# Second layer of a two-layer transformer: Silu in one ScalarE pass, one VectorE multiply from PSUM, exponentials in two groups a run

## Chip, cores and metric

The kernel runs on one core of one Trainium2 chip. The metric is the device time of one execution in microseconds (us); the median of a few runs stands for a kernel. A trace of one profiled execution is read beside it.

## What is computed

Two transformer layers work on 8192 tokens of width 128, in fp32. Each layer adds an attention and an expert layer, both computed from the same normalised input. The change touches the second layer only. Its attention is linear attention with random features; its expert layer runs two cycles over the tokens, each with a router that picks two of six experts, six expert networks and two shared networks:

```python
xn = _layernorm(x)
x = x + _L1_attn_ref(xn, ...) + _L1_ffn_ref(xn, ...)
# attention: 16 heads of 8, 64 features each
comb = einsum('bhnd,md->bhnm', dn, proj) - norm_sq
feat = exp(comb - max(comb)) / sqrt(m) + EPS
# expert network, for each of 6 experts and 2 shared parts
h = x @ Wup + bup
h = silu(h @ Wg + bg) * h
eo = h @ Wdown + bdown
# then: weights from softmax over the chosen two, y = rms_norm(residual + z) * norm_w
```

## The kernel before

`second_block` handles the second layer. The 64 tiles of 128 tokens are taken in 16 groups of four tiles (512 tokens). A **run** is one cycle of the expert layer on one group, and half of the group's attention: 32 runs in all. Four runs (two groups, two cycles each) make one turn of a hardware loop. A run has eight **slots**, one for each step x: steps 0 and 1 are the shared networks, steps 2 to 7 the experts.

Each engine executes its own list in order, written out slot by slot in a function `slot` for that engine; `over_runs` calls them so that a window runs from slot 5 of one run to slot 4 of the next. Engines meet through semaphores only; a wait holds everything behind it on its engine.

For step x before the change:

- TensorE makes the gate product (`gate`, three passes, into one of two PSUM banks `ps_g`) and the up product (`up`, into the single bank `ps_u`). The gate weights are multiplied by the up weights beforehand, so that both products start from x. `product` (lines 134 to 136) is three fp32r matmuls of 512 columns.
- ScalarE makes `th` = tanh of half the gate value (line 1702) and `h` = up value plus bias (Identity, line 1697). The latter frees `ps_u`, and TensorE's next up product waits for it (`h_ready`, line 1895).
- VectorE makes `gh` = (gate + bias) * h (line 1549) and `h2` = (th + 1) * gh (line 1554). The factor 0.5 that is left over is in the down weights, halved once by GpSimd (lines 1367, 1368).
- TensorE multiplies `h2` by the down weights two slots later (`down_step`, line 1904), into the single bank `ps_d`; VectorE adds the four tiles to the sum with the router's weights (`gather`, line 1570).

Around these steps the attention's work of the same run is spread over the slots. In slots 0, 1, 2 and 4 TensorE makes one feature product at the slot's end (`comb`, eight matmuls into the one pair of banks `ps_c`; it waits until the pair was read, `c_read`). VectorE takes the maxima and subtracts them (`feature`, lines 1585 and 1587, last in the same slot), ScalarE takes the exponentials (`exp`, lines 1708 and, for keys, an addition at 1711) in slots 1, 2, 3 and 5. In slots 3 and 6 TensorE transposes q's features into `ps_c` (`turn_q`, line 1830; it waits for the exponential), and ScalarE copies them out (`q_turned`, line 1717), which frees `ps_c`. In slot 5 follow `key_values` and the next group's `values`, in slot 6 `turn_key_values` (line 1857) and the next run's router logits (line 1808), in slot 7 `attend` (line 1865). In slot 0 VectorE divides the attention's result (`normalise`, lines 1609 to 1613) after `turn_attended` (line 1873).

On VectorE the next run's router (lines 1526 to 1532, small dependent instructions) stands first in slot 7; its Tanh on ScalarE (line 1734) comes after the attention's copy; the end of the routing stands first in slot 0. Then come, in each slot, the step's two multiplies and the sum.

Of the kernel before, what the change touches and what calls it, by code (L numbers as in the profile page):

```python
# [21 lines left out]
ALU = mybir.AluOpType  # L22
# [1183 lines left out]
def second_block(nc, core, out_dram, slots_out):  # L1206
# [14 lines left out]
    with ExitStack() as ctx:  # L1221
# [9 lines left out]
        SET_DVE, SET_POOL = 14, 13  # L1231
# [14 lines left out]
        half_b = sb("s_half_b", [P, STEPS])  # L1246
        h = sb("s_h", [P, 2, N])
        th = sb("s_th", [P, 2, N])
        gh = sb("s_gh", [P, 2, N])
        h2 = sb("s_h2", [P, 2, N])  # L1250
        acc = sb("s_acc", [P, 2, GROUP, P])
        down = sb("s_down", [P, STEPS - 1, P])
# [42 lines left out]
        up_made, h_ready, gate_made, th_ready = sem("s_up_made"), sem("s_h_ready"), sem("s_gate_made"), sem("s_th_ready")  # L1295
        h2_ready, down_made, acc_step = sem("s_h2_ready"), sem("s_down_made"), sem("s_acc_step")
        gh_ready = sem("s_gh_ready")
# [27 lines left out]
        def step(x):  # L1325
            if x < NS:
                return (weights("s_up")[:, x, :], field(core, "s_up_b")[:, x:x + 1], field(core, "s_gw"),
                        field(core, "s_gw_b"), E1)
            e = x - NS
            return up_w[:, e, :], field(core, "up_b")[:, e:e + 1], gw_w[:, e, :], field(core, "gw_b")[:, e:e + 1], e  # L1330
# [34 lines left out]
        def _(pool):  # L1365
            c = Chain(pool, set_pool)
            c.step(pool.tensor_scalar(down[:, 0:E1, :], weights("down"), 0.5, None, ALU.mult))
            c.step(pool.tensor_scalar(down[:, E1, :], field(core, "s_down"), 0.5, None, ALU.mult))
# [107 lines left out]
        def _(dve):  # L1476
# [24 lines left out]
            c.link(dve.tensor_scalar(half_b[:, :], gate_b[:, :], 0.5, None, ALU.mult))  # L1501
# [43 lines left out]
            def silu(r, x):  # L1545

                dve.wait_ge(gate_made, 8 * r.b + x + 1 + BASE)
                dve.wait_ge(h_ready, 8 * r.b + x + 1 + BASE)
                dve.scalar_tensor_tensor(gh[:, x % 2], ps_g[x % 2][:, :], gate_b[:, x:x + 1], h[:, x % 2],  # L1549
                                         ALU.add, ALU.mult).then_inc(gh_ready, 1)  # L1550
                dve.wait_ge(gh_ready, 8 * r.b + x + 1 + BASE)
                dve.wait_ge(th_ready, 8 * r.b + x + 1 + BASE)
                dve.wait_ge(down_made, 8 * r.b + x - 1 + BASE)
                dve.scalar_tensor_tensor(h2[:, x % 2], th[:, x % 2], 1.0, gh[:, x % 2],  # L1554
                                         ALU.add, ALU.mult).then_inc(h2_ready, 1)
# [92 lines left out]
            def slot(k, prev, run, nxt, far):  # L1648
                if k == 7 and nxt:
                    router(nxt)  # L1650
                if k == 0 and run:
                    routed(run)
                r, x = behind(k, 1, prev, run)
                if r:
                    silu(r, x)
                r, x = behind(k, 2, prev, run)
                if r and x >= NS - 1:
                    gather(r, x)
                if k == 0 and prev:
                    normalise(prev)  # L1660
                if k == 3 and prev:
                    finish(prev)
                    rms_norm(prev)
                if nxt and nxt.cyc == 0:
                    if k == 1:
                        moments(nxt)
                    if k == 3:
                        norm(nxt)
                if k == 5 and nxt:
                    values(nxt)  # L1670
                if k == 6:
                    kv_mask(run)
                    if nxt:
                        logits(nxt)
                if run and k in (0, 1, 2, 4):
                    feature(run, {0: 0, 1: 1, 2: 2, 4: 3}[k])
# [4 lines left out]
        def _(act):  # L1681
# [12 lines left out]
            def up(r, x):  # L1694
                act.wait_ge(up_made, 8 * r.b + x + 1 + BASE)
                act.wait_ge(gh_ready, 8 * r.b + x - 1 + BASE)
                act.activation(h[:, x % 2], ps_u[:, :], ACT.Identity, bias=step(x)[1]).then_inc(h_ready, 1)  # L1697

            def tanh(r, x):
                act.wait_ge(gate_made, 8 * r.b + x + 1 + BASE)  # L1700
                act.wait_ge(h2_ready, 8 * r.b + x - 1 + BASE)
                act.activation(th[:, x % 2], ps_g[x % 2][:, :], ACT.Tanh, bias=half_b[:, x:x + 1],  # L1702
                               scale=0.5).then_inc(th_ready, 1)
# [32 lines left out]
            def slot(k, prev, run, nxt, far):  # L1736
                if run:
                    tanh(run, k)
                    up(run, k)
                if k == 1 and prev:  # L1740
                    move(prev, AT, att[:, :, :].rearrange("p t n -> p (t n)"), ps_n[:, 0:256])
                if run:
# [6 lines left out]
                    if k in (1, 2, 3, 5):  # L1749
                        exp(run, {1: 0, 2: 1, 3: 2, 5: 3}[k])  # L1750
# [15 lines left out]
        def _(pe):  # L1766
# [119 lines left out]
            def gate(r, x):  # L1886
                pe.wait_ge(gh_ready, 8 * r.b + x - 1 + BASE)
                pe.wait_ge(th_ready, 8 * r.b + x - 1 + BASE)
# [5 lines left out]
            def up(r, x):  # L1894
                pe.wait_ge(h_ready, 8 * r.b + x + BASE)
# [3 lines left out]
            def down_step(r, x):  # L1899
                pe.wait_ge(h2_ready, 8 * r.b + x + 1 + BASE)  # L1900
                pe.wait_ge(acc_step, SUMS * r.b + (4 * (x - NS) + 4 if x >= NS else 0) + BASE)
                for t in range(GROUP):

                    last = pe.matmul(ps_d[:, tiles(t)], h2[:, x % 2, tiles(t)],  # L1904
                                     down[:, step(x)[4], :], start=(x == 0 and t == 0) or x >= NS, stop=x >= NS,
# [18 lines left out]
            def slot(k, prev, run, nxt, far):  # L1924
# [3 lines left out]
                if r:  # L1928
                    down_step(r, x)
                    if x == NS - 1:  # L1930
                        biases(r)
                if run:
# [34 lines left out]
                if run and k in (0, 1, 2, 4):  # L1967
                    comb(run, {0: 0, 1: 1, 2: 2, 4: 3}[k])
# [122 lines left out]
```

## Time and profile before

| | |
|---|---|
| median of 3 runs | 2365.16 us (2364.24 to 2371.75) |
| profiled execution, its own time | 2366.44 us |
| its span, first to last instruction | 2364.5 us |
| TensorE busy (weight loads apart) | 2033.5 us, 86% of the span |
| VectorE busy | 1946.7 us, 82% |
| ScalarE busy | 1215.9 us, 51% |
| GpSimd busy | 668.3 us, 28% |
| mean granted clock of TensorE | 0.987 of full speed |

The shares are means over several stages; the first layer takes about the first 1066 us, and the second layer the rest. PE is TensorE, DVE VectorE, ACT ScalarE, POOL GpSimd. A timeline line gives the start and the duration in us, engine, line of the kernel, operation, the tile written and the tiles read (buffer numbers left out, so that `h2` reads `s_h`), and the time the engine waited before it with what released it. TensorE's matmuls are pipelined, so the distance from one start to the next is shorter than a duration.

### The profile page before, as it was taken

To read this page: it belongs to the slowest core of one execution; us is meant where nothing else is said; L and a number is where in the kernel's file an instruction comes from. 1 tells how busy PE (TensorE), PEld (TensorE's weight loads), DVE (VectorE), ACT (ScalarE), POOL (GpSimd) and SP (SyncE) were. 2 spreads that over 40 slices of the span, in tenths; PEclk is the share of its full clock that TensorE was granted. 3 is DMA by queue.
4 is the path that set the end of the run, shared out by engine and by line. 5 is a ranking of instruction groups with operands and counts; after the bars stand their busy time and mean duration, and the time that the engine had idled before them with its cause. 6 is when DMAs were issued, how large, how long until landed. Compare 5 with 4: busy or idle time off the path is not lost.

```text
span 2364.5 us, 48601 instructions
## 1 busy us (share of the span) xinstructions
PE 2033.5 (86%) x13758; PEld 1522.2 (64%) x13758; DVE 1946.7 (82%) x4846; ACT 1215.9 (51%) x1950; POOL 668.3 (28%) x1019
## 2 busy tenths in 40 slices
PE   6117999999999997787998988989989889899897
PEld 6104666666666664665777777767767777777776
DVE  5776888888888885346999998998999989999997
ACT  3003555655556555333554655555556555556564
POOL 3012454455544555004031121130311211202110
PEclk9999999999999999898999999999999999999999
DMA  6000111110111100560000000000000000000000
GB/s 242 0 0 25 29 29 30 29 29 27 29 29 30 29 27 19 145 162 10 1 14 8 6 10 7 6 15 2 12 9 5 11 7 6 15 2 12 8 1 10
DMA packets 74098, 64.18 MB, mean 27 GB/s; under 512 B 8208, under 2 KB 70544, under 8 KB 73648
## 3 DMA queue, kind: packets, MB, share of 16 engines
q1 hardware_dynamic: 69744, 53.35, 7.9%
q0 software_dynamic: 4160, 8.53, 1.1%
q8 instruction: 87, 1.43, 0.2%
q14 instruction: 107, 0.88, 0.1%
HBM read 24.49 MB, written 20.58 MB: 19 GB/s over the span
## 4 chain that ended last, share of the span: by engine, by line
PE 21%; DVE 21%; issue 9%; ACT 2%; DVEq 1%; POOL 0%; ACTq 0%; POOLq 0%
DVE s_acc L1570 5%; PE s_ps_d L1904 5%; DVE s_gh L1549 3%; DVE s_fmax L1585 3%; PE s_ps_c L134 3%; PE s_ps_c L136 2%; PE s_ps_c L1822 2%; PE s_ps_c L135 2%; DVE s_cur L1638 1%; PE s_ps_u L134 1%; DVE s_feat L1587 1%; PE s_ps_d L1913 1%; PE s_ps_u L136 1%; PE s_ps_u L135 1%; ACT s_feat L1708 1%
## 5 line engine op out<-in xcount | busy, mean ns | idle before, releaser
L767 DVE TENSOR_REDUCE a_mx<-a_ps_a 128x2 f32<-128x512 f32 x512 | 334.7, 684 | 74.3 <-PE a_ps_a L925 72.2
L1697 ACT ACTIVATE s_h<-s_ps_u,pack 128x512 f32<-128x512 f32 x256 | 176.0, 687 | 279.5 <-PE s_ps_u L136 279.5
L1904 PEld LDWEIGHTS s_ps_d<-s_down,s_h 128*128 128x128 f32 x2048 | 263.2, 191 | 83.4 <-DVE s_acc L1570 57.4
L1904 PE MATMUL s_ps_d<-s_down,s_h 128*128 128x128 f32 x2048 | 277.0, 278 | 38.9 <-DVE s_acc L1570 38.9
L861 ACT ACTIVATE a_ex<-a_ps_s 128x1024 f32<-128x1024 f32 x256 | 261.4, 1022 | 8.9 <-PE a_ps_s L946 8.5
L1702 ACT ACTIVATE s_th<-s_ps_g,s_half_b 128x512 f32<-128x512 f32 x256 | 174.7, 683 | 170.6 <-PE s_ps_g L136 170.1
L925 PE MATMUL a_ps_a<-a_kz,a_qs 128*128 128x512 f32 x512 | 222.5, 466 | 35.5 <-ACT a_full L855 16.7
L1570 DVE SCALAR_TENSOR_TENSOR s_acc<-s_ps_d,s_w,s_acc 128x128 f32<-128x128 f32 x768 | 215.0, 342 | 0.7 <-PE s_ps_d L1904 0.7
L946 PE MATMUL a_ps_s<-a_qm,a_kz 128*128 128x256 f32 x1024 | 209.4, 326 | 0.0
L1549 DVE SCALAR_TENSOR_TENSOR s_gh<-s_ps_g,s_gate_b,s_h 128x512 f32<-128x512 f32 x256 | 190.4, 744 | 11.9 <-issue 11.6
L646 POOL CAST a_upper<-a_full 128x256 fp32r<-128x256 f32 x256 | 114.9, 449 | 297.8 <-ACT a_full L855 213.6
L1554 DVE SCALAR_TENSOR_TENSOR s_h<-s_th,s_gh 128x512 f32<-128x512 f32 x256 | 181.8, 710 | 14.8
L1585 DVE TENSOR_REDUCE s_fmax<-s_ps_c 128x16 f32<-128x1024 f32 x128 | 156.0, 1219 | 45.7 <-PE s_ps_c L1822 45.5
L914 PE MATMUL a_ps_a<-a_xpt,pack 128*128 128x256 f32 x512 | 171.1, 418 | 10.9 <-ACT a_full L855 5.8
L925 PEld LDWEIGHTS a_ps_a<-a_kz,a_qs 128*128 128x128 f32 x512 | 97.6, 191 | 111.1 <-ACT a_full L855 63.5
L946 PEld LDWEIGHTS a_ps_s<-a_qm,a_kz 128*128 128x128 f32 x1024 | 156.6, 189 | 14.4 <-issue 2.1
L1587 DVE TENSOR_TENSOR s_feat<-s_ps_c,s_fmax 128x1024 f32<-128x1024 f32 x128 | 156.7, 1224 | 4.4
L961 PE MATMUL a_ps_o<-a_ex,a_vs 128*32 128x256 f32 x2048 | 158.9, 391 | 1.3 <-ACT a_ex L861 1.3
L1446 POOL TENSOR_SCALAR s_msq<-s_msq 128x4 f32<-128x4 f32 x32 | 6.2, 194 | 532.4 <-ACT s_sq L1761 532.4
L1708 ACT ACTIVATE s_feat<-s_feat 128x1024 f32<-128x1024 f32 x128 | 134.5, 1051 | 14.1 <-DVE s_feat L1587 14.1
L134 PE MATMUL s_ps_g<-s_x_hi,s_gate_hi 128*128 128x512 f32 x256 | 113.0, 442 | 27.6 <-DVE s_gh L1549 15.1
L855 ACT ACTIVATE a_full<-a_ps_a,a_bq,a_small 128x256 f32<-128x256 f32 x128 | 72.2, 564 | 118.4 <-DVE a_qs L754 53.1
(339 smaller groups left out, 4585.8 us busy)
## 6 DMA issues: line engine op xcount, KB each, us to landing
a_kz<-a_ks SPq DMA_DIRECT2D x256, 64.0 KB, 2.0
slots_in<-n_zero SPq DMA_DIRECT2D x8, 736.0 KB, 19.3
e_xs<-slots_in SPq DMA_DIRECT2D x23, 256.0 KB, 2.9
e_w<-pack_dram SPq DMA_DIRECT2D x46, 128.0 KB, 2.3
slots_out<-e_y SPq DMA_DIRECT2D x23, 256.0 KB, 2.5
x<-x_dram SPq DMA_DIRECT2D x8, 512.0 KB, 4.3
out_dram<-s_res SPq DMA_DIRECT2D x16, 256.0 KB, 2.3
pack<-pack_dram SPq DMA_DIRECT2D x1, 2656.0 KB, 13.8
```

The lines of the kernel that those rows point to most:

```text
L134: pe.matmul(out, lh, rh, start=start, stop=False)
L767: dve.tensor_reduce(mx[:, r.par, t, 4 * g + 2 * jp:4 * g + 2 * jp + 2], ps_a[place % 2][:, :].rearrange("p (h k) -> p h k", h=2), AX.X, AL ...
L861: act.activation(ex[:, u % 2], ps_s[u % 2][:, :].rearrange("p (j q) -> p j q", j=4), ACT.Exp).then_inc(exped, 1)
L925: pe.matmul(ps[:, :], qs[:, r.par, g, t * P:(t + 1) * P], kz[:, r.par, g, 2 * jp:2 * jp + 2, :], start=True, stop=True).then_inc(rows_made, 1)
L946: last = pe.matmul(ps_s[u % 2][:, j * SEQ:(j + 1) * SEQ], kz[:, b.par, g, j, kt * P:(kt + 1) * P], qm[:, g, :], start=True, stop=True)
L1549: dve.scalar_tensor_tensor(gh[:, x % 2], ps_g[x % 2][:, :], gate_b[:, x:x + 1], h[:, x % 2], ALU.add, ALU.mult).then_inc(gh_ready, 1)
L1554: dve.scalar_tensor_tensor(h2[:, x % 2], th[:, x % 2], 1.0, gh[:, x % 2], ALU.add, ALU.mult).then_inc(h2_ready, 1)
L1570: dve.scalar_tensor_tensor(acc[:, r.side, t, :], ps_d[:, tiles(t)], w[:, r.side, t, e:e + 1], acc[:, r.side, t, :], ALU.mult, ALU.add).the ...
L1585: dve.tensor_reduce(fmax[:, i % 2, :], ps, AX.X, ALU.max).then_inc(f_own, 1)
L1587: dve.tensor_tensor(feat[:, i].rearrange("p (h m) -> p h m", m=M), ps, fmax[:, i % 2, :].unsqueeze(2).broadcast_to([P, HEADS, M]), ALU.sub ...
L1697: act.activation(h[:, x % 2], ps_u[:, :], ACT.Identity, bias=step(x)[1]).then_inc(h_ready, 1)
L1904: last = pe.matmul(ps_d[:, tiles(t)], h2[:, x % 2, tiles(t)], down[:, step(x)[4], :], start=(x == 0 and t == 0) or x >= NS, stop=x >= NS, ...
```

## The change

ScalarE computes Silu of the gate value with its bias in one instruction into `sl`; VectorE adds the up bias and multiplies by `sl` in one instruction that reads the up bank. Tanh of the steps, Identity, `gh`, the halved weights and the halved bias go. TensorE's up product now waits for `h2_ready` of the step before. The feature product `comb` moves ahead of the up product in its slot. The four exponentials of a run are taken in slot 3 (three of them) and slot 5 (one).

```diff
+        sl = sb("s_sl", [P, 2, N])
...
                return (weights("s_up")[:, x, :], field(core, "s_up_b")[:, x:x + 1], field(core, "s_gw"),
-                        field(core, "s_gw_b"), E1)
+                        field(core, "s_gw_b"), field(core, "s_down"))
             e = x - NS
-            return up_w[:, e, :], field(core, "up_b")[:, e:e + 1], gw_w[:, e, :], field(core, "gw_b")[:, e:e + 1], e
+            return up_w[:, e, :], field(core, "up_b")[:, e:e + 1], gw_w[:, e, :], field(core, "gw_b")[:, e:e + 1], weights("down")[:, e, :]
 
...
             c = Chain(pool, set_pool)
-            c.step(pool.tensor_scalar(down[:, 0:E1, :], weights("down"), 0.5, None, ALU.mult))
-            c.step(pool.tensor_scalar(down[:, E1, :], field(core, "s_down"), 0.5, None, ALU.mult))
             c.link(pool.memset(v[:, :, :, :, :], 0.0))
...
             c.link(dve.tensor_scalar(gate_b[:, 0:NS], ps_u[:, 0:NS], field(core, "s_gw_b"), None, ALU.add))
-            c.link(dve.tensor_scalar(half_b[:, :], gate_b[:, :], 0.5, None, ALU.mult))
             assert c.n == SET_DVE, c.n
...
 
-            def silu(r, x):
-
-                dve.wait_ge(gate_made, 8 * r.b + x + 1 + BASE)
-                dve.wait_ge(h_ready, 8 * r.b + x + 1 + BASE)
-                dve.scalar_tensor_tensor(gh[:, x % 2], ps_g[x % 2][:, :], gate_b[:, x:x + 1], h[:, x % 2],
-                                         ALU.add, ALU.mult).then_inc(gh_ready, 1)
-                dve.wait_ge(gh_ready, 8 * r.b + x + 1 + BASE)
-                dve.wait_ge(th_ready, 8 * r.b + x + 1 + BASE)
+            def gated(r, x):
+
+                dve.wait_ge(sl_ready, 8 * r.b + x + 1 + BASE)
+                dve.wait_ge(up_made, 8 * r.b + x + 1 + BASE)
                 dve.wait_ge(down_made, 8 * r.b + x - 1 + BASE)
-                dve.scalar_tensor_tensor(h2[:, x % 2], th[:, x % 2], 1.0, gh[:, x % 2],
+                dve.scalar_tensor_tensor(h2[:, x % 2], ps_u[:, :], step(x)[1], sl[:, x % 2],
                                          ALU.add, ALU.mult).then_inc(h2_ready, 1)
...
                 if r:
-                    silu(r, x)
+                    gated(r, x)
                 r, x = behind(k, 2, prev, run)
...
 
-            def up(r, x):
-                act.wait_ge(up_made, 8 * r.b + x + 1 + BASE)
-                act.wait_ge(gh_ready, 8 * r.b + x - 1 + BASE)
-                act.activation(h[:, x % 2], ps_u[:, :], ACT.Identity, bias=step(x)[1]).then_inc(h_ready, 1)
-
-            def tanh(r, x):
+            def silu(r, x):
                 act.wait_ge(gate_made, 8 * r.b + x + 1 + BASE)
                 act.wait_ge(h2_ready, 8 * r.b + x - 1 + BASE)
-                act.activation(th[:, x % 2], ps_g[x % 2][:, :], ACT.Tanh, bias=half_b[:, x:x + 1],
-                               scale=0.5).then_inc(th_ready, 1)
+                act.activation(sl[:, x % 2], ps_g[x % 2][:, :], ACT.Silu, bias=gate_b[:, x:x + 1]).then_inc(sl_ready, 1)
 
...
                 if run:
-                    tanh(run, k)
-                    up(run, k)
+                    silu(run, k)
                 if k == 1 and prev:
...
                         move(run, OT, ot[:, :, :, :].rearrange("p a t n -> p (a t n)"), ps_n[:, :])
-                    if k in (1, 2, 3, 5):
-                        exp(run, {1: 0, 2: 1, 3: 2, 5: 3}[k])
+                    for i in {3: (0, 1, 2), 5: (3,)}.get(k, ()):
+                        exp(run, i)
                     if k in (3, 6):
...
             def gate(r, x):
-                pe.wait_ge(gh_ready, 8 * r.b + x - 1 + BASE)
-                pe.wait_ge(th_ready, 8 * r.b + x - 1 + BASE)
+                pe.wait_ge(sl_ready, 8 * r.b + x - 1 + BASE)
                 if x == 0:
...
             def up(r, x):
-                pe.wait_ge(h_ready, 8 * r.b + x + BASE)
+                pe.wait_ge(h2_ready, 8 * r.b + x + BASE)
                 product(pe, ps_u[:, :], (up_hi[:, x, :], up_lo[:, x, :]),
...
                     last = pe.matmul(ps_d[:, tiles(t)], h2[:, x % 2, tiles(t)],
-                                     down[:, step(x)[4], :], start=(x == 0 and t == 0) or x >= NS, stop=x >= NS,
+                                     step(x)[4], start=(x == 0 and t == 0) or x >= NS, stop=x >= NS,
                                      skip_group_check=True)
...
                         biases(r)
+                if run and k in (0, 1, 2, 4):
+                    comb(run, {0: 0, 1: 1, 2: 2, 4: 3}[k])
                 if run:
...
                     attend(run)
-                if run and k in (0, 1, 2, 4):
-                    comb(run, {0: 0, 1: 1, 2: 2, 4: 3}[k])
                 if run and k in (3, 6):
```

## Rows read from the trace of the kernel before

**Rows 1.** Busy time of each engine in one stretch of the second layer

```profile
core 0: us, PE busy (x) PEld busy (x) DVE busy (x) ACT busy (x) POOL busy (x), PEclk, DMA share, GB/s
...
1600.00:2000.00 400.00, 366.12 (x2545) 297.30 (x2543) 366.99 (x932) 227.63 (x389) 79.53 (x92) 1.00 0.03 8
```

**Rows 2.** What VectorE waited for, 1120 to 2330 us

```profile
DVE s_fmax L1585 <- PE s_ps_c L1822: 44.1, 64, 1.3
DVE s_gh L1549 <- issue: 11.6, 6, 2.1
```

**Rows 3.** ScalarE's router Tanh, line 1734: duration, first and last start

```profile
L1734 ACT ACTIVATE s_top<-s_top x32: 196/197/207, 1100.7 to 2312.8; 128x4 f32<-128x4 f32 x32
```

**Rows 4.** Groups by line: name, tiles, count | busy us, mean ns | idle before

```profile
L1549 DVE SCALAR_TENSOR_TENSOR s_gh<-s_ps_g,s_gate_b,s_h 128x512 f32<-128x512 f32 x256 | 190.4, 744 | 11.9 <-issue 11.6 <-ACT s_h L1697 0.3
L1554 DVE SCALAR_TENSOR_TENSOR s_h<-s_th,s_gh 128x512 f32<-128x512 f32 x256 | 181.8, 710 | 14.8
L1697 ACT ACTIVATE s_h<-s_ps_u,pack 128x512 f32<-128x512 f32 x256 | 176.0, 687 | 279.5 <-PE s_ps_u L136 279.5
L1702 ACT ACTIVATE s_th<-s_ps_g,s_half_b 128x512 f32<-128x512 f32 x256 | 174.7, 683 | 170.6 <-PE s_ps_g L136 170.1
```

**Rows 5.** ScalarE in order of time: the stage's table load

```profile
1104.50 1.28 ACT L1708 ACT_TABLE_LOAD   x1
1105.79 1.06 ACT L1708 ACTIVATE s_feat<-s_feat 128x1024 f32<-128x1024 f32 x1
```

**Rows 6.** VectorE in order of time, one run: start, us, line, tiles

```profile
1761.56 0.17 DVE L1518 TENSOR_TENSOR s_g<-s_ps_m,pack 128x24 f32<-128x24 f32 x1
...
1764.95 0.75 DVE L1549 SCALAR_TENSOR_TENSOR s_gh<-s_ps_g,s_gate_b,s_h 128x512 f32<-128x512 f32 x1
...
1770.62 0.24 DVE L1609 TENSOR_SCALAR s_den<-s_ps_m 128x16 f32<-128x16 f32 x2
...
1771.71 1.22 DVE L1585 TENSOR_REDUCE s_fmax<-s_ps_c 128x16 f32<-128x1024 f32 x1
1772.96 1.22 DVE L1587 TENSOR_TENSOR s_feat<-s_ps_c,s_fmax 128x1024 f32<-128x1024 f32 x1
```

**Rows 7.** TensorE in order of time, the same run

```profile
1760.23 0.38 PE L1857 MATMUL s_ps_n<-pack,s_kvt 128*128 128x128 f32 x2
...
1761.26 1.07 PE L1830 MATMUL s_ps_c<-pack,s_feat 128*128 128x128 f32 x8
1762.09 0.48 PE L134 MATMUL s_ps_g<-s_x_hi,s_gate_hi 128*128 128x512 f32 x1
...
1763.68 0.48 PE L134 MATMUL s_ps_u<-s_x_hi,s_up_hi 128*128 128x512 f32 x1
...
1764.55 1.07 PE L1865 MATMUL s_ps_n<-s_qpt,s_kv 128*32 128x256 f32 x16
...
1769.22 0.60 PE L1873 MATMUL s_ps_m<-pack,s_ot 128*128 128x128 f32 x4
1769.58 0.47 PE L134 MATMUL s_ps_c<-s_wp_hi,s_x_hi 128*128 128x512 f32 x1
...
1771.51 0.39 PE L134 MATMUL s_ps_g<-s_x_hi,s_gate_hi 128*128 128x512 f32 x1
...
1773.00 0.48 PE L134 MATMUL s_ps_u<-s_x_hi,s_up_hi 128*128 128x512 f32 x1
...
1773.77 0.38 PE L1878 MATMUL s_ps_n<-pack,s_at 128*128 128x128 f32 x2
...
1774.35 0.48 PE L134 MATMUL s_ps_c<-s_wp_hi,s_x_hi 128*128 128x512 f32 x1
...
1782.79 1.15 PE L1913 MATMUL s_ps_d<-pack,s_wt 8*128 8x128 f32 x8
...
1792.92 1.08 PE L1851 MATMUL s_ps_n<-s_feat,s_v 128*32 128x128 f32 x32
...
1794.40 0.47 PE L134 MATMUL s_ps_g<-s_x_hi,s_gate_hi 128*128 128x512 f32 x1
```

**Rows 8.** ScalarE in order of time, the same run

```profile
1785.47 1.05 ACT L1708 ACTIVATE s_feat<-s_feat 128x1024 f32<-128x1024 f32 x1
...
1787.52 1.00 ACT L1717 ACTIVATE s_qpt<-s_ps_c 128x1024 f32<-128x1024 f32 x1
```

More of the change, by code:

```diff
@@ L1230, in second_block @@
         SCALE = 1.0 / math.sqrt(HD)
-        SET_DVE, SET_POOL = 14, 13
+        SET_DVE, SET_POOL = 13, 11
         stats = sb("s_stats", [P, GROUP, 6])
@@ L1245, in second_block @@
         gate_b = sb("s_gate_b", [P, STEPS])
[L1246 to L1249, printed above, removed]
+        sl = sb("s_sl", [P, 2, N])
         h2 = sb("s_h2", [P, 2, N])
         acc = sb("s_acc", [P, 2, GROUP, P])
-        down = sb("s_down", [P, STEPS - 1, P])
         msq = sb("s_msq", [P, GROUP])
@@ L1294, in second_block @@
         c_made, c_read = sem("s_c_made"), sem("s_c_read")
-        up_made, h_ready, gate_made, th_ready = sem("s_up_made"), sem("s_h_ready"), sem("s_gate_made"), sem("s_th_ready")
+        up_made, gate_made, sl_ready = sem("s_up_made"), sem("s_gate_made"), sem("s_sl_ready")
         h2_ready, down_made, acc_step = sem("s_h2_ready"), sem("s_down_made"), sem("s_acc_step")
-        gh_ready = sem("s_gh_ready")
         route, tanh_in, tanh_out, w_ready = sem("s_route"), sem("s_tanh_in"), sem("s_tanh_out"), sem("s_w_ready")
```

## Prediction

> **What bounds the kernel now.** I read the busy time by stretch first: in a 400 us piece of the second layer VectorE is busy 366.99, TensorE 366.12, ScalarE 227.63 us [rows 1]. Two engines look equally full, so the next view is what VectorE waits for. Over 1210 us of this stage it waits 44.1 us in 64 places for TensorE's feature products and 11.6 us in 6 for nothing visible [rows 2]: about 5%. It does its list almost without pause, so VectorE sets the pace; TensorE, whose busy time includes modelled tails, waits for it in between. The reader should see that this is nearly a tie: TensorE's 366 of 400 says that taking work from VectorE can give little before TensorE's own list is the bound, and that new waits on TensorE cost in full.
>
> The unit of account is one run (512 tokens, one cycle). The router's Tanh is made once a run, 32 times, from 1100.7 to 2312.8 us: 31 periods of **39.10 us** [rows 3].
>
> **Part by part.**
>
> The multiply by the gate with its bias (744 ns, 256 times) goes; the other VectorE multiply (710 ns) now reads PSUM as the first did, so I price it at 744 [rows 4]. VectorE loses 190.4 us and gains 256 x 0.034 = 8.7: 181.7 us less, 5.7 a run.
>
> ScalarE loses Identity (687 ns) and its Tanh (683 ns) becomes Silu; Silu is in no row. The nearest is the Tanh of the same shape with the same kind of bias; I take 0.69 us; bounds 0.53 and 1.05, half and all of an Exp of twice the columns [rows 5]. Saving 176.0 us [rows 4], on an engine with 40% of its time idle.
>
> Exp and Silu need a table switch, if they are in different sets, as Gelu and Exp are here: the stage has one load, before the first Exp behind the expert layer's Gelu, 1.28 us, and that Exp begins 1.29 us after the load began [rows 5]. With groups at slots 3 and 5 a run has four switches (to Exp, to Silu, twice): 4 x 32 x 1.28 = 164 us, which eats ScalarE's saving. Three of the four lie in ScalarE's idle time; the one ahead of the three exponentials of slot 3 does not (below). Bounds for it: 0, if one set held both, and twice the row. The Trainium skill, "ScalarE: Activation LUTs", section "What ACT_TABLE_LOAD costs", says that a switch is 1283 ns of load plus about 1380 ns of drain, 2.66 us, and asks to batch by set. The trace agrees on the load and shows no such pause between load and Exp. An estimate by that page: 128 switches, 340 us instead of 164.
>
> The two halvings of the down weights and that of the bias, once per execution, I count as nothing: other preparations of the stage run beside them, and one instruction per 2364 us can't decide.
>
> **The waits.** These decide. Before, PSUM's single up bank was freed by ScalarE's Identity, and TensorE's up product waited for that alone. Now the up product of step k waits for VectorE's multiply of step k-1. Behind that wait in TensorE's queue stand the slot's transposes, the attention's products and the next gate. VectorE does this multiply first in its slot, except in slot 7, where the router's chain stands ahead of it, and behind the previous slot's feature work. To cover it the feature product ("comb") goes ahead of the up product; but it waits for VectorE to have read the one feature bank, and now holds the up product behind it. On ScalarE the Silu of slot 3 precedes all three exponentials, and TensorE's q transposes wait for the second; behind the group on ScalarE stand the copy of the turned q, which frees the feature bank, the next Silu and the next group's copy. SP's and GpSimd's queues are not touched in the loop.
>
> I follow one run round its loop of dependences, from the router's first sum on VectorE (time 0) to the next, with durations from one run before [rows 6 to 8], start to start where nothing waits in between.
>
> 1. Router 1761.56 to 1764.95, 3.39; multiply 0.75: 4.15. Up product of step 7 starts 4.2. TensorE was ready at about 2.1: logits end 0.3 before time 0, q transposes 0.83, gate and down 1.59 [rows 6, 7]. **Stall 2.1.**
> 2. Up 0.87, attend 1.07, gate and down 1.59, comb 1.93, up 0.77, transposes 0.60 to their end [rows 7]: 11.0. (The other branch, attention copy, router's Tanh, routing, multiply, ends earlier.)
> 3. VectorE divides, then takes the features of comb 0: from 1770.62 to the end of the subtraction, 3.57 [rows 6]: 14.6. Comb 1 waits for that; TensorE was ready at 10.4 + 0.36 + 1.59 = 12.35. **Stall 2.3.**
> 4. Comb 1 to 16.6. TensorE's up and two transposes 1.35, gate and down 1.59: 19.55; VectorE's features 0.2 later plus 2.48: 19.3. Nearly a tie; I take 19.55.
> 5. Comb 2 1.93, up 0.77, four projections 0.36 (as the four transposes), gate 0.8 (half of 1.59): 23.4.
> 6. ScalarE: 0.2 to notice, Silu 0.69, load 1.29, Exp and its addition 2.05, second Exp 1.05 [rows 4, 5, 8]: 28.7. TensorE was ready at 23.4 + 0.8 + 1.15 + 0.77 = 26.1. **Stall 2.6.** Third Exp with addition and the copy of q: 2.05 + 1.0, to 31.7; TensorE, ready for comb 3 at 31.1, **stalls 0.6.**
> 7. Comb 3 to 33.65, features (0.2 + 2.48) and multiply: 37.1. Up of step 5 was ready at 36.4. **Stall 0.7.**
> 8. Up 0.87, key-values and values 1.48, gate and down 1.59, up 0.77, then 1.33 from the key-value transposes to the router's sum (1760.23 to 1761.56) [rows 6, 7]: **43.1.**
>
> The stalls sum to 8.3, TensorE's own work is 34.8, below 35.8 by the busy share (366.12 of 400 of 39.1). The loop leaves out the moments of the next group (every other pair of runs) and the loop turn, both in the 39.1; so 43.1 leans low.
>
> **Sum.** 43.1 - 39.1 = 4.0 more a run, x 31 = 124 us. The profiled execution took 2366.4 us (span 2364.5, 1.9 around it), 1.3 above the median of the three: 2366.4 + 124 = **2490 us**. VectorE's 5.7 us a run become waiting time, not shorter runs.
>
> **The rivals.**
>
> *TensorE becomes the bound, and the run gets shorter.* Decides if comb and the exponentials come early enough that only the router's hold (2.1) remains: then 34.8 + 2.1 = 36.9 a run, 2.2 less, x 31 = 68 us: 2298. For it: VectorE paces nearly everything now [rows 2], and 5.7 us of its list go. Against: the chain above crosses from TensorE to VectorE and back in every slot with one bank for up and one pair for the features; each crossing is in order and has a row. The point from which it decides: the stalls must sum to less than 4.3 instead of 8.3.
>
> *A dearer switch.* If a switch at work costs twice the one load shown, slot 3's chain is 1.29 longer: 40 us more, 2530. For it: the row shows one load only, in a quiet place, and ScalarE may have to empty first. Against: the gap in that row is nil [rows 5]. The drain that the Trainium skill ("ScalarE: Activation LUTs", "What ACT_TABLE_LOAD costs") adds would by estimate make this 1.38 a run, 2533.
>
> *Nothing.* The stalls about eat VectorE's gain, 2360 to 2370: needs their sum within 0.3 of 4.3; nothing in the rows points there.
>
> *The change does not do what it says*: one set holds both functions, no load at all. Then 1.29 a run less in step 6 and 2450; inside my range, still slower.
>
> **How the numbers follow.** Forecast (slower by waits, load as shown or none) 0.73; dearer switch 0.10; TensorE-bound and faster 0.13; nothing 0.04. About 0.3% is what a measurement of this kernel can tell from no change. Faster 0.13, same 0.04, slower 0.83. The range: about 2400 if half of the stalls of steps 3, 6 and 7 (6.2) fall away through work that runs ahead (3.1 x 31 = 96 us less); 2550 for the dearer switch and half a us of moments a run. Both outer cases below 2400 hold 0.17.
>
> **What would show it.** VectorE's busy share in the second layer near 70%, TensorE's near 80%; the up products waiting for the multiply about 2 us once a run, behind the router; comb waiting for the subtraction about 2 us at slot 1; the q transposes waiting for Exp about 2.6 us; 128 loads of 1.28 us; period near 43. The loads at 2.6 us, or ScalarE's Silu waiting for them at slot 4, would be the second rival. Wrong altogether: a period under 39, or TensorE's waits under 4 us a run.

## The result, and the profile after

The changed kernel takes **2593.99 us** (median of 4 runs, 2592.34 to 2598.98) against 2366.53 (2364.24 to 2371.75): a ratio of 1.0958, 95% interval [1.0939, 1.0978]. It is slower by 227 us, where the forecast was 124 slower, and it lies above the forecast's range. Times below are medians of the fast executions: one execution each of fill (2608.91 us) and router (2591.80 us), at a granted clock of 0.84 and 0.82 over the whole span, is left out.

ScalarE's router Tanh after the change, line 1716:

```profile
L1716 ACT ACTIVATE s_top<-s_top x32: 196/197/207, 1102.2 to 2533.2; 128x4 f32<-128x4 f32 x32
```

It answers to [rows 3]. The 31 periods are now (2533.2 - 1102.2) / 31 = 46.16 us instead of 39.10: 7.06 x 31 = 219 of the 227 us. Nearly all of the loss is in the loop of runs. The stretch of [rows 1] after the change, two neighbouring runs, and four short pieces that are read further down (busy time by stretch: us, TensorE, weight loads, VectorE, ScalarE, GpSimd, then the granted clock, DMA share, GB/s):

```profile
1600.00:2000.00 400.00, 329.54 (x2107) 266.90 (x2108) 272.44 (x720) 192.71 (x293) 68.66 (x81) 0.93 0.02 6
...
1651.77:1702.13 50.36, 41.35 (x251) 33.83 (x250) 32.56 (x89) 22.83 (x35) 6.71 (x8) 0.88 0.03 7
1702.13:1745.00 42.87, 35.95 (x250) 29.44 (x249) 29.35 (x77) 22.73 (x36) 4.15 (x5) 1.00 0.00 1
...
1749.50:1752.80 3.30, 1.31 (x10) 1.05 (x8) 3.20 (x7) 0.69 (x1) 0.00 (x0) 1.00 0.00 0
1752.80:1756.00 3.20, 3.12 (x7) 2.48 (x8) 1.71 (x6) 0.00 (x0) 0.00 (x0) 0.50 0.00 0
...
1710.00:1713.50 3.50, 3.48 (x18) 2.86 (x19) 2.94 (x7) 0.38 (x1) 0.00 (x0) 1.00 0.00 0
1706.50:1710.00 3.50, 1.45 (x11) 1.18 (x9) 3.40 (x8) 0.69 (x1) 0.00 (x0) 1.00 0.00 0
```

VectorE has fallen from 92% to 68% of the stretch and TensorE from 92% to 82%: neither is full, so the engines wait for each other. The second thing to see is in the column after GpSimd's. The granted clock of TensorE was 1.00 in this stretch before and is 0.93 now. Run by run it differs: one run at clock 1.00 takes 42.87 us, its neighbour at 0.88 takes 50.36. The two are not alike in all else: the neighbour also holds the next group's moments (mean and variance of its tokens, on VectorE) and the turn of the hardware loop (89 instead of 77 VectorE instructions), so the difference is not the clock alone. The run fill below parts the two. A run without moments, loop turn or other additions, like that of 42.87, is called a **bare run** from here on.

The groups of instructions that answer to [rows 4], and TensorE's three waiting groups (name, tiles, count | busy us, mean ns | idle before and its releasers):

```profile
L1542 DVE SCALAR_TENSOR_TENSOR s_h<-s_ps_u,pack,s_sl 128x512 f32<-128x512 f32 x256 | 190.4, 744 | 14.7 <-issue 7.8 <-PE s_ps_d L1884 4.1 <-ACT s_sl L1685 1.6
L1685 ACT ACTIVATE s_sl<-s_ps_g,s_gate_b 128x512 f32<-128x512 f32 x256 | 175.8, 687 | 234.0 <-PE s_ps_g L136 227.3
...
L134 PE MATMUL s_ps_c<-s_wp_hi,s_x_hi 128*128 128x512 f32 x256 | 120.1, 469 | 71.9 <-DVE s_feat L1575 68.3 <-ACT s_qpt L1699 3.6
L134 PE MATMUL s_ps_u<-s_x_hi,s_up_hi 128*128 128x512 f32 x256 | 117.9, 461 | 97.4 <-DVE s_h L1542 97.4
...
L1685 ACT ACT_TABLE_LOAD x65 | 83.4, 1283 | 1.2
L1690 ACT ACT_TABLE_LOAD x64 | 82.1, 1283 | 1.2
L1811 PE MATMUL s_ps_c<-pack,s_feat 128*128 128x128 f32 x512 | 81.4, 310 | 74.8 <-ACT s_feat L1690 74.8
```

The multiply took 744 ns and Silu 687, as priced (744 and 690). TensorE waits for VectorE's multiply (97.4 us), for VectorE's features (68.3, and 3.6 for the copy of q) and for ScalarE's exponentials (74.8): 244.1 us over 32 runs, 7.6 a run, where the forecast had 8.3 (the two count a wait from different points; see below).

The same waits in TensorE's order of time; the last number is the time waited and what ended it:

```profile
1699.60 0.50 PE L134 MATMUL s_ps_u<-s_x_hi,s_up_hi 128*128 128x512 f32 x1 [1.76 <-DVE s_h L1542]
...
1710.02 0.50 PE L134 MATMUL s_ps_c<-s_wp_hi,s_x_hi 128*128 128x512 f32 x1 [2.06 <-DVE s_feat L1575]
...
1723.98 1.09 PE L1811 MATMUL s_ps_c<-pack,s_feat 128*128 128x128 f32 x8 [2.31 <-ACT s_feat L1690]
...
1726.93 0.49 PE L134 MATMUL s_ps_c<-s_wp_hi,s_x_hi 128*128 128x512 f32 x1 [0.27 <-ACT s_qpt L1699]
...
1732.29 0.50 PE L134 MATMUL s_ps_u<-s_x_hi,s_up_hi 128*128 128x512 f32 x1 [0.49 <-DVE s_h L1542]
...
1742.47 0.50 PE L134 MATMUL s_ps_u<-s_x_hi,s_up_hi 128*128 128x512 f32 x1 [1.78 <-DVE s_h L1542]
...
1746.30 0.40 PE L135 MATMUL s_ps_c<-s_wp_hi,s_x_lo 128*128 128x512 f32 x1
1746.53 0.40 PE L136 MATMUL s_ps_c<-s_wp_lo,s_x_hi 128*128 128x512 f32 x1
...
1752.88 0.79 PE L134 MATMUL s_ps_c<-s_wp_hi,s_x_hi 128*128 128x512 f32 x1 [2.06 <-DVE s_feat L1575]
1753.47 0.63 PE L135 MATMUL s_ps_c<-s_wp_hi,s_x_lo 128*128 128x512 f32 x1
1753.89 0.63 PE L136 MATMUL s_ps_c<-s_wp_lo,s_x_hi 128*128 128x512 f32 x1
```

Behind the wait that ends at 1752.88 the passes of the feature product start 0.42 us apart (1753.47 to 1753.89); the same two passes of the product before stood 0.23 apart (1746.30 to 1746.53). The short pieces above give the reason: the granted clock is 0.50 in the piece that begins at 1752.80, the lower of the two levels (1.2 GHz instead of 2.4). The wait before it is 2.06 us long, but so is the one that ends at 1710.02, and behind that one the clock is 1.00. So the same wait sometimes costs clock and sometimes not.

### The profile page after: what moved, and what is told of

The parts are those of the page before. It is cut to its first block and busy times, and to the rows that moved or that the text cites. A ratio compares the mean times of both kernels' runs of the same rounds, so it can differ in the third digit from the quotient of the medians.

```text
span 2590.5 us, 47476 instructions
## 1 busy us (share of the span) xinstructions
PE 2121.7 (82%) x13758; PEld 1591.7 (61%) x13758; DVE 1794.8 (69%) x4589; ACT 1231.8 (48%) x1822; POOL 662.5 (26%) x1017
## 3 DMA queue, kind: packets, MB, share of 16 engines
q8 instruction: 87, 1.43, 0.2%
## 5 line engine op out<-in xcount | busy, mean ns | idle before, releaser
L1884 PEld LDWEIGHTS s_ps_d<-pack,s_h 128*128 128x128 f32 x2048 | 284.9, 201 | 26.5 <-issue 1.1
L1685 ACT ACTIVATE s_sl<-s_ps_g,s_gate_b 128x512 f32<-128x512 f32 x256 | 175.8, 687 | 234.0 <-PE s_ps_g L136 227.3
L1884 PE MATMUL s_ps_d<-pack,s_h 128*128 128x128 f32 x2048 | 284.1, 284 | 0.9 <-DVE s_acc L1558 0.9
L1542 DVE SCALAR_TENSOR_TENSOR s_h<-s_ps_u,pack,s_sl 128x512 f32<-128x512 f32 x256 | 190.4, 744 | 14.7 <-issue 7.8
L134 PE MATMUL s_ps_u<-s_x_hi,s_up_hi 128*128 128x512 f32 x256 | 117.9, 461 | 97.4 <-DVE s_h L1542 97.4
L134 PE MATMUL s_ps_c<-s_wp_hi,s_x_hi 128*128 128x512 f32 x256 | 120.1, 469 | 71.9 <-DVE s_feat L1575 68.3
L1811 PE MATMUL s_ps_c<-pack,s_feat 128*128 128x128 f32 x512 | 81.4, 310 | 74.8 <-ACT s_feat L1690 74.8
L134 PE MATMUL s_ps_g<-s_x_hi,s_gate_hi 128*128 128x512 f32 x256 | 130.4, 509 | 1.7 <-issue 1.7
```

The source lines that it names most:

```text
L134: pe.matmul(out, lh, rh, start=start, stop=False)
L1542: dve.scalar_tensor_tensor(h2[:, x % 2], ps_u[:, :], step(x)[1], sl[:, x % 2], ALU.add, ALU.mult).then_inc(h2_ready, 1)
L1685: act.activation(sl[:, x % 2], ps_g[x % 2][:, :], ACT.Silu, bias=gate_b[:, x:x + 1]).then_inc(sl_ready, 1)
```

## The experiments

The theory: the loss is the chain of waits that the forecast walked round, and TensorE's lower clock, which those waits cause, comes on top. The rivals put it elsewhere: in other waits, or in the table switches. A and B mean what the expectation of each run calls so. All ratios are to the kernel before, run on the same chip.

**Idle products in the three long waits (fill).** Matmuls whose results nobody reads stand ahead of the waits, so that TensorE is busy while it would wait.

```diff
+            def fill(r, ps, n):
+                for _ in range(n):
+                    pe.matmul(ps[:, :], gate_hi[:, 0, :], x_hi[:, r.side, r.cyc], start=True, stop=True)
...
+                if k == 1 and run and prev:
+                    fill(run, ps_n, 8)
+                if k == 7:
+                    after(KV, run.b + 1)
+                    fill(run, ps_n, 8)
...
+                if run and k == 3:
+                    fill(run, ps_m, 9)
```

> The changed kernel with 25 idle products a run put on TensorE ahead of its three long waits (8 before the up product of slot 7, 8 before comb in slot 1, 9 before the q transposes of slot 3); they write free banks that are overwritten before they are read. Theory A (the waits cost what was predicted, about 4 us a run, and the other 3 us a run are TensorE's clock, which falls in and behind the waits): granted clock of the second layer from 0.93 to about 1.00, period from 46.2 to 43 to 44 us, time 2500 to 2530 us, though more work is done. Rival B (the surplus is in the chain itself, table loads or longer waits, and the clock only goes with it): the idle products change nothing or add a little, 2590 to 2620 us.

2522.79 us, ratio 1.0659 [1.0635, 1.0683], as theory A had it: 25 matmuls more in every run, and 71 us **less** than the changed kernel. Its router Tanh, and four neighbouring runs by stretch (the last line is the earliest):

```profile
L1716 ACT ACTIVATE s_top<-s_top x32: 197/197/207, 1101.0 to 2463.7; 128x4 f32<-128x4 f32 x32
```

```profile
1669.26:1712.14 42.88, 41.60 (x275) 33.82 (x274) 29.37 (x77) 22.74 (x36) 4.15 (x5) 1.00 0.00 1
1712.14:1755.91 43.77, 41.67 (x275) 33.84 (x274) 30.26 (x77) 22.74 (x36) 9.52 (x11) 1.00 0.03 7
1755.91:1800.35 44.44, 41.91 (x275) 33.89 (x274) 33.17 (x89) 22.74 (x35) 12.16 (x14) 1.00 0.05 13
1623.74:1669.26 45.52, 42.17 (x275) 33.94 (x274) 32.50 (x89) 22.75 (x36) 6.73 (x8) 1.00 0.03 7
```

The clock is 1.00 in each, and nothing else was made easier: the work that TensorE waits for is the same. So the mean period (2463.7 - 1101.0) / 31 = 43.96 is what the waits cost at full clock, 4.86 over 39.10, and the clock costs the other 46.16 - 43.96 = 2.20 a run, 68 us. The shortest of the four runs is bare, and it takes what the bare run of the changed kernel took at full clock (42.88 and 42.87), so the idle products add nothing there. The others are up to 2.6 us longer. Moments and the loop turn are two reasons. The run of 43.77 has neither; there one small instruction of the routing lasts 1.08 us instead of 0.18, beside an addition on GpSimd:

```profile
1748.64 1.28 POOL L1412 TENSOR_TENSOR x<-x,s_yr 128x512 f32 x1 [0.27 <-POOL s_yr L1408]
...
1748.88 1.08 DVE L1502 TENSOR_TENSOR s_eq<-s_gb,s_top 128x24 f32<-128x24 f32 x1
```

Slot 7's multiply, which TensorE's up product waits for, stands behind the routing. Such a long instruction is found in two of every four runs, 14 of the 31, in fill and in the changed kernel. That GpSimd's addition is its cause was not tested.

**No table switches (tanh).** Tanh takes Silu's place, so Silu is left out; the trace has no table load between Tanh and Exp in the loop.

```diff
-                act.activation(sl[:, x % 2], ps_g[x % 2][:, :], ACT.Silu, bias=gate_b[:, x:x + 1]).then_inc(sl_ready, 1)
+                act.activation(sl[:, x % 2], ps_g[x % 2][:, :], ACT.Tanh, bias=gate_b[:, x:x + 1]).then_inc(sl_ready, 1)
```

> The changed kernel with Tanh in Silu's place (so the output is not the layer's: Silu is left out), which shares Exp's set: no table switch in the loop. Theory A (only the load ahead of slot 3's exponentials is on the chain, 1.3 us a run, and some clock comes back): 2525 to 2560 us. Rival B (the loads are the surplus, 3 us a run): 2470 to 2500 us. Rival C (loads are all hidden): 2590 us.

2516.37 us, ratio 1.0635 [1.0611, 1.066], 78 us less: between the ranges of A and B, so more than the one load on the chain and less than all. Between 1200 and 2400 us, the wait of the q transposes falls from 60.3 us in 26 places to 25.0 in 28, 1.43 a run, about one load. That is 44 us over 31 periods; the granted clock rose too, from 0.942 to 0.962 over the span, and how much of the other 34 us that is was not measured. The four switches a run cost 78 us in this order, and the kernel without any is still 6% slower than before.

**The two holds on VectorE, one by one and together (router, feat, rf).** In the first, the routing of slot 7 stands behind that slot's multiply; in the second, the features of slot 0 stand ahead of the division; the third has both.

```diff
-                if k == 7 and nxt:
-                    router(nxt)
...
                     gated(r, x)
+                if k == 7 and nxt:
+                    router(nxt)
```

```diff
+                if k == 0 and run:
+                    feature(run, 0)
                 if k == 0 and prev:
                     normalise(prev)
...
-                if run and k in (0, 1, 2, 4):
+                if run and k in (1, 2, 4):
```

> The changed kernel with VectorE's router behind the multiply in slot 7. Theory A: the up product's wait of 1.8 to 2 us there goes, and no other takes its place in full: period down by 1.5 to 3 us, 2500 to 2550 us. Rival B (the router's Tanh and the end of the routing are late next, at slot 0): 2570 to 2600 us.

2538.49 us, ratio 1.073 [1.0707, 1.0754], within A.

> The changed kernel with VectorE's features of slot 0 ahead of the division of the attention. Theory A: the wait of comb in slot 1, 2.06 us, goes: 2500 to 2540 us with some clock. Rival B (the features are read no earlier, since VectorE waits for comb instead of for the transposes, or the division is late next): 2570 to 2600 us.

2544.84 us, ratio 1.0752 [1.0732, 1.0773], 5 us above A's range.

> Router behind the multiply in slot 7 and features of slot 0 ahead of the division, both edits together. Theory A (the two waits are separate stretches of one loop): the sum of both, about 102 us, 2480 to 2505 us, with some clock back. Rival B (one shifts into the other, as both lie around slots 7 to 1): 2515 to 2545 us.

2474.2 us, ratio 1.0437 [1.0415, 1.0459], 6 us below A's range. Alone they give 55 and 49 us, together 120: the holds lie one behind the other on one chain, and neither hides the other. Where the 15 us beyond the sum come from was not traced. With the routing behind, the up products' wait for the multiply is 20.3 us in 27 places between 1200 and 2400, instead of 85.3 in 52. Not all of that is won: in router a new wait appears, of which the changed kernel has none in that stretch: the down product waits for a sum that now stands behind the routing.

```profile
PE s_ps_d L1884 <- DVE s_acc L1558: 24.5, 27, 1.0
```

**The feature product back at the slot's end (combback).**

```diff
-                if run and k in (0, 1, 2, 4):
-                    comb(run, {0: 0, 1: 1, 2: 2, 4: 3}[k])
                 if run:
                     up(run, k)
...
+                if run and k in (0, 1, 2, 4):
+                    comb(run, {0: 0, 1: 1, 2: 2, 4: 3}[k])
                 if run and k in (3, 6):
```

> The changed kernel with comb back at the end of its slot, as before the change. Theory A (comb ahead of the up product covers part of the up product's new wait, and the loss is in the waits themselves): without it up waits for the features of the slot before in slots 1 and 2, about 1 to 4 us a run more, 2620 to 2720 us. Rival B (comb ahead holds up the up product and is a part of the loss): 2520 to 2580 us.

2661.31 us, ratio 1.1223 [1.1199, 1.1246], as A had it, 67 us more than with the whole change; between 1200 and 2400 us the up products wait for the multiply in 148 places instead of 52 (208.5 us instead of 85.3). So the move of comb is a part of the change that helps.

**The exponentials back in slots 1, 2, 3 and 5 (spread).**

```diff
-                    for i in {3: (0, 1, 2), 5: (3,)}.get(k, ()):
-                        exp(run, i)
+                    if k in (1, 2, 3, 5):
+                        exp(run, {1: 0, 2: 1, 3: 2, 5: 3}[k])
```

> The changed kernel with the exponentials back in slots 1, 2, 3 and 5, so eight table loads a run instead of four. Theory A (loads cost only where they lie on the chain; the wait of the q transposes, 2.3 us, shrinks): 2530 to 2590 us. Rival B (each load costs its 1.28 us): 128 more, 2720 to 2760 us.

2688.87 us, ratio 1.1342 [1.1313, 1.137]: 95 us more than with the change. It lies between the ranges of A, which failed, and B, which is nearer. What TensorE waits for between 1200 and 2400 us (engine, tile and releaser: us in total, times, longest), and ScalarE in one run:

```profile
PE s_ps_c L134 <- ACT s_qpt L1699: 126.8, 24, 5.3
...
PE s_ps_c L1811 <- ACT s_feat L1690: 4.1, 12, 0.3
```

```profile
1803.08 1.28 ACT L1690 ACT_TABLE_LOAD   x1
...
1806.54 1.28 ACT L1685 ACT_TABLE_LOAD   x1
...
1808.54 1.28 ACT L1690 ACT_TABLE_LOAD   x1
...
1812.51 1.28 ACT L1685 ACT_TABLE_LOAD   x1
...
1814.51 1.28 ACT L1690 ACT_TABLE_LOAD   x1
...
1817.85 1.00 ACT L1699 ACTIVATE s_qpt<-s_ps_c 128x1024 f32<-128x1024 f32 x1
```

The wait for the exponential shrinks to 4.1 us, as two of the three come earlier; but five loads now stand on ScalarE ahead of the copy of q, and TensorE's comb 3 waits up to 5.3 us for that copy, which frees the feature bank. So grouping the exponentials was right: it is the second part of the change that helps. The price of a switch depends here on what is queued behind it.

**Exponentials and the copy of q ahead of slot 3's Silu (rf_early).** On top of rf.

```diff
+                if run and k == 3:
+                    for i in (0, 1, 2):
+                        exp(run, i)
+                    q_turned(run, 0)
                 if run:
                     silu(run, k)
...
-                    for i in {3: (0, 1, 2), 5: (3,)}.get(k, ()):
-                        exp(run, i)
-                    if k in (3, 6):
-                        q_turned(run, k // 6)
+                    if k == 5:
+                        exp(run, 3)
+                    if k == 6:
+                        q_turned(run, 1)
```

> Both edits, and in slot 3 the three exponentials and the copy of q ahead of the Silu. Theory A (the three long waits are the whole loss, with the clock behind them): TensorE's waits fall to 2 to 3 us a run, the clock returns to 0.99, period 36.5 to 38.5, time 2290 to 2350 us, below the kernel before. Rival B (a late Silu in slot 4 takes the place of the late exponentials): 2400 to 2480 us.

2386.04 us, ratio 1.0063 [1.0042, 1.0083], 88 us less than rf: the third wait is gone (between 1200 and 2400 us 0.3 us of it are left, of 67.4), with the same 129 loads and the same work. It lies above A's range (2290 to 2350) and below B's: the three waits and the clock were not the whole loss.

**The next group's moments behind the features of slot 1 (rf_early_m).** On top of rf_early.

```diff
-                    if k == 1:
-                        moments(nxt)
...
                     feature(run, {1: 1, 2: 2, 4: 3}[k])
+                if nxt and nxt.cyc == 0 and k == 1:
+                    moments(nxt)
```

> The run before (router behind the multiply, features of slot 0 first, exponentials of slot 3 ahead of the Silu) with the moments of the next group behind the features of slot 1. Theory A (the 1.5 us wait of comb in slot 2 lies in every fourth run or so, with the clock drop behind it): 20 us of wait and 10 to 30 us of clock less, 2335 to 2360 us. Rival B (TensorE is the bound there, the wait moves on): 2380 to 2390 us.

2365.98 us, ratio 0.9993 [0.9984, 1.0002]: equal to the kernel before, and 6 us above A's range. Comb's wait for the features falls from 20.2 us in 14 places to 1.5 in 7 between 1200 and 2400.

**The routing further back, behind the sum of slot 7 (best).** On top of rf_early_m.

```diff
-                if k == 7 and nxt:
-                    router(nxt)
...
                     gather(r, x)
+                if k == 7 and nxt:
+                    router(nxt)
```

> The same with the router also behind the sum of slot 7, so that the down product of slot 0 does not wait for that sum (25 us of waits). Theory A: 2310 to 2345 us, period 37 to 38, granted clock 0.99 or more: faster than the kernel before the change. Rival B (the routing ends later and holds the multiply of slot 0): not better than the run with the router ahead of the sum.

2387.29 us, ratio 1.0081 [1.0067, 1.0095]: a miss, and rival B. The down product no longer waits for the sum, but between 1200 and 2400 us the up products wait 71.1 us in 84 places for the multiply, which the later end of the routing holds in slot 0.

**The same order of VectorE without switches (notable).** VectorE's order of best, with Tanh in Silu's place (Silu is left out). On ScalarE the exponentials are back in slots 1, 2, 3 and 5 and the copy of q stands last in slot 3 again, so more than the switches differs from best. ScalarE's edit, against the changed kernel:

```diff
-                act.activation(sl[:, x % 2], ps_g[x % 2][:, :], ACT.Silu, bias=gate_b[:, x:x + 1]).then_inc(sl_ready, 1)
+                act.activation(sl[:, x % 2], ps_g[x % 2][:, :], ACT.Tanh, bias=gate_b[:, x:x + 1]).then_inc(sl_ready, 1)
...
-                    for i in {3: (0, 1, 2), 5: (3,)}.get(k, ()):
-                        exp(run, i)
+                    if k in (1, 2, 3, 5):
+                        exp(run, {1: 0, 2: 1, 3: 2, 5: 3}[k])
```

> The same order of VectorE with Tanh in Silu's place (Silu is left out) and the exponentials back in slots 1, 2, 3 and 5, so no table load in the loop. Theory A (with short waits, TensorE's own 35 to 36 us a run are the bound and the loads no longer matter much): 2280 to 2320 us. Rival B (the loads are still on the chain): more than 60 us below the run with Silu.

2354.22 us, ratio 0.9939 [0.9923, 0.9955]: without any switch only 33 us less than best, above A's 2320 and short of B's 60 us. In this order the switches are not the main thing that holds it, as far as a run with several differences can show; of TensorE's waits for the multiply 47.1 us are left in the same stretch.

**Key-values ahead of the up product of slot 5 (best2).** On top of rf_early_m. There the up product of slot 5 waits 1.09 us a run for a multiply behind the features of slot 4, while the key-values products behind it are ready.

```diff
+                if k == 5:
+                    after(OUT, run.b)
+                    key_values(run)
+                    if nxt:
+                        after(TURN, nxt.b + 1)
+                        values(nxt)
                 if run:
                     up(run, k)
...
-                if k == 5:
-                    after(OUT, run.b)
-                    key_values(run)
-                    if nxt:
-                        after(TURN, nxt.b + 1)
-                        values(nxt)
```

> The kernel with moments behind the features, with key-values and the next group's values ahead of the up product of slot 5 on TensorE. A (the up product of slot 5 was ready early and waited 1.1 us for a multiply that stands behind the features of slot 4; 1.4 us of ready work in front covers that): its waits for the multiply fall from 39 us to under 10 between 1200 and 2300, and the time to 2330 to 2350 (1.1 x 31 = 34 us, less what moves on), faster than both kernels. B (the wait moves on: key-values waits for the exponentials, or the later up product makes VectorE's multiply of slot 5 and the sum behind it late, which the down product of slot 7 waits for): 2355 to 2375, with a new or longer wait on key-values or on the down products.

**2322.85 us**, ratio 0.9805 [0.9785, 0.9825]: 2% faster than the kernel before, and 7 us below A's range. TensorE's waits between 1200 and 2300 us, first of rf_early_m, then of best2:

```profile
PE s_ps_u L134 <- DVE s_h L1542: 38.0, 52, 1.1
...
PE s_ps_d L1890 <- DVE s_acc L1558: 25.5, 28, 1.0
```

```profile
PE s_ps_d L1890 <- DVE s_acc L1558: 17.6, 28, 1.2
...
PE s_ps_u L134 <- DVE s_h L1542: 14.2, 30, 0.5
```

One full-clock run of rf_early_m, and the four runs of a loop turn of best2:

```profile
1611.53:1649.85 38.32, 35.81 (x250) 29.28 (x248) 29.07 (x78) 22.77 (x36) 4.14 (x5) 1.00 0.01 1
```

```profile
1592.79:1629.04 36.25, 35.55 (x250) 29.38 (x248) 29.04 (x78) 22.70 (x35) 4.15 (x5) 1.00 0.00 1
1629.04:1665.47 36.43, 35.73 (x250) 29.38 (x248) 29.20 (x76) 22.81 (x35) 9.54 (x11) 1.00 0.03 9
1665.47:1703.14 37.67, 35.98 (x249) 29.22 (x248) 33.24 (x90) 22.84 (x34) 12.10 (x14) 1.00 0.06 15
1703.14:1745.04 41.90, 37.19 (x248) 30.49 (x248) 33.20 (x92) 22.70 (x34) 6.71 (x8) 0.96 0.03 8
```

TensorE's idle time in a run falls from 38.32 - 35.81 = 2.51 us to 36.25 - 35.55 = 0.70, more than the one wait of 1.09: in these two runs the down product's wait shrinks too, from 0.88 to 0.15. TensorE is now the bound, 98% busy in that run by the profile's count. The run with the loop turn is still 41.90, with a granted clock of 0.96; what could be had there was not tried.

## Why the prediction was right about the direction and wrong about the size

**Right: what the change does.** VectorE's two multiplies of 190.4 and 181.8 us became one of 190.4: 181.8 us, forecast 181.7. None of it shortened a run; it became waiting time, as step by step foretold.

**Right: the chain, place by place.** Counted from the up product of step 7 (4.2 in the forecast, 1699.60 in the trace), the forecast's walk and the bare run at full clock go like this:

| TensorE starts | forecast | measured |
|---|---|---|
| comb 1, behind the features (step 3) | 10.4 | 10.42 |
| q transposes, behind the exponential (step 6) | 24.5 | 24.38 |
| comb 3, behind the copy of q (step 6) | 27.5 | 27.33 |
| up product of step 5 (step 7) | 32.9 | 32.69 |
| up product of the next step 7, behind the routing (steps 8 and 1) | 43.1 | 42.87 |

No place is off by more than 0.23 us, so step 8's 43.1 was not luck. The waits printed in the trace look smaller than the forecast's, 6.9 us against 8.3, since the trace counts a wait from the modelled end of the matmul before it and the forecast from the time at which the next one could start. Counted the forecast's way (1.59 us from a gate's start until its down product is through) they sum to 8.1, and TensorE's own work is 34.8, as forecast. The runs router, feat and rf_early each remove one of the three long waits and bring 55, 49 and 88 us: each was on the chain.

**Right: the switches.** There are 129 loads of 1283 ns, forecast 128. ScalarE around slot 3 of the changed kernel, in order of time:

```profile
1718.83 0.69 ACT L1685 ACTIVATE s_sl<-s_ps_g,s_gate_b 128x512 f32<-128x512 f32 x1 [2.33 <-PE s_ps_g L136]
1719.54 1.28 ACT L1690 ACT_TABLE_LOAD   x1
1720.83 1.06 ACT L1690 ACTIVATE s_feat<-s_feat 128x1024 f32<-128x1024 f32 x1
...
1725.87 1.00 ACT L1699 ACTIVATE s_qpt<-s_ps_c 128x1024 f32<-128x1024 f32 x1
1726.89 1.28 ACT L1685 ACT_TABLE_LOAD   x1
1728.19 0.69 ACT L1685 ACTIVATE s_sl<-s_ps_g,s_gate_b 128x512 f32<-128x512 f32 x1
```

From the start of a load to the next ACTIVATE are 1.29 and 1.30 us, and the load begins 0.02 after the ACTIVATE before it ends. So the dearer switch did not happen, though the time came out above its 2530. The Trainium skill ("ScalarE: Activation LUTs", "What ACT_TABLE_LOAD costs") gives 1283 ns of load, which these rows confirm, and 1380 ns of drain, which they do not show.

**Wrong: the step "Sum".** It took 43.1 - 39.1 = 4.0 for every one of the 31 periods. Two terms were missing:

| term of the 227 us | a run | x 31 |
|---|---|---|
| waits of the bare chain, as forecast (43.1 - 39.1) | 4.0 | 124 |
| what most runs hold beside the bare loop (43.96 - 43.1, fill) | 0.86 | 27 |
| lower clock of TensorE (46.16 - 43.96, fill) | 2.20 | 68 |
| outside the 31 periods, and rounding | | 8 |

The larger one, the clock, stood nowhere. The stretch of the kernel before that the forecast read has it at 1.00 [rows 1], and the forecast carried the durations of one run [rows 7] into a kernel in which TensorE waits 7.6 us a run. The share of the clock is shown by one run, fill, alone; idle products that overrun a wait by a little make it, if anything, look smaller.

The smaller one comes from setting unlike things against each other. 43.1 is a bare run; 39.1 is a mean over all runs, with moments, loop turn and long routing instructions in it. The run that the forecast's rows come from is itself a bare one, from 1761.56 [rows 6] to the next run's sum on VectorE:

```profile
1798.71 0.17 DVE L1518 TENSOR_TENSOR s_g<-s_ps_m,pack 128x24 f32<-128x24 f32 x1
```

That is 37.15 us. So the change made a bare run 42.87 - 37.15 = 5.72 longer, not 4.0, while what the other runs add in the mean fell at full clock from 39.10 - 37.15 = 1.95 to 43.96 - 42.87 = 1.09. The forecast allowed half a us for moments at the upper end of its range.

With the waits and these additions (124 + 27) the time would have been 2366.4 + 151 = 2517 us, inside the range; fill, which takes the clock away and leaves the waits, measured 2523. What carried the time out of the range is the clock.

**The rivals.** "TensorE becomes the bound" needed the stalls below 4.3 us a run; with 8.1, counted the forecast's way, it fell. With another order of the lists the condition can be met: best2 reaches 36.25 and 36.43 us in two of four runs, with 0.70 us of idle time each. The four runs shown take 38.1 us in the mean, still above the rival's 36.9; most of the difference is the run with the loop turn (41.90). "Nothing" and "no load" fell with the waits and the 129 loads.

## What to carry to other kernels

Work taken from one of two engines that are nearly tied gains only what the waits between them allow: walk the loop of dependences through the new order first, and on each in-order queue move up whatever another engine waits for. Here the same instructions took 2594 or 2323 us by order alone. Set a bare run against a bare run, and price what only some runs hold apart from it. When waits are added on TensorE, price the matmuls behind them at the lower clock too, as a term with a bound of its own.

## What the runs showed of the hardware that was not expected

TensorE's granted clock fell without any long pause: in the stretch from 1600 to 2000 us no wait of TensorE is longer than 3.1 us, and yet the clock was 0.93 there instead of 1.00. A part at the lower level (0.50, 1.2 GHz) began behind one wait of 2.06 us and not behind another of the same length. Giving TensorE 25 useless matmuls a run brought it back to 1.00 and made the kernel 71 us faster. A small VectorE instruction of 0.18 us lasted 0.94 to 1.31 us in 14 runs of fill; in the run shown it ran beside a GpSimd addition. The Trainium skill ("TensorE: Matmul & The Clock Gate", Part 1) has the two levels and ties them to how busy the engine has been; the pieces at 0.50 and 1.00 agree.
